# Layer 1 of a two-layer GNN kernel: VectorE operations with at most one SBUF operand, the rest in PSUM

### What does this kernel compute?

```python
def _mlp(h, W, b, gamma, beta):
    h = jax.nn.relu(h @ W + b)
    mu = jnp.mean(h, axis=0)
    var = jnp.mean(jnp.square(h - mu), axis=0)
    return gamma * (h - mu) * jax.lax.rsqrt(var + EPS) + beta
node_feat = _mlp(x, W_node, b_node, g_node, beta_node)
edge_feat = _mlp(edge_attr, W_edge, b_edge, g_edge, beta_edge)
message = jnp.concatenate([x[row], x[col], edge_feat], axis=1)
message = _mlp(message, W_msg, b_msg, g_msg, beta_msg)
agg = jax.ops.segment_sum(message, col, num_segments=node_feat.shape[0])
return agg + node_feat
...
h = jnp.maximum(_layernorm(x, axis=-1), 0.0)
x = x + _L0_gnn_ref(h, ...)
h = jnp.maximum(_layernorm(x, axis=-1), 0.0)
x = x + _L1_gnn_ref(h, ...)
```

### What was edited?

The sums read the ReLU's input from PSUM and apply the maximum themselves, the squares are written to PSUM, the scale row stays in PSUM, and the scaled product goes to PSUM (`ps_y`), from which the add reads it. So no VectorE operation of these has two SBUF inputs. To make room in PSUM, the transposes of the nodes (`ps_hT`) have one buffer in place of two. TensorE's node matmul now also waits for VectorE's sum of the group before (`u_added`), and the loads of the feature stage wait for `y_scaled`, not for `y_made`.

```diff
-        a_row = ph.sb("scale_row", [P, C])
...
-        u_sq = k.hold[:, 5 * G * C:6 * G * C].rearrange("p (t c) -> p t c", c=C)
...
-        ps_hT = [ph.ps(f"hT{s}", [P, W]) for s in range(2)]
+        ps_hT = ph.ps("hT", [P, W])
         ps_u = ph.ps("u", [P, G, C])
+        ps_sq = ph.ps("u_squared", [P, G, C])
+        ps_y = (ps_u, ps_sq)
+        a_row = ps_hT[:, 0:C]
...
                 def u_load(y):
                     if y >= 4:
-                        sp.wait_ge(y_made, y - 3)
+                        sp.wait_ge(y_scaled, y - 3)
...
                 def u_sums(t, v):
-                    u = u_at(t, v, 2)
+                    u = u_at(t, v, 1)
...
                     for r, ts in parts:
-                        last = V.tensor_tensor(u_sum[0:r, 0, ts, :], u_sum[0:r, 0, ts, :], u_sb[0:r, u % 3, ts, :], ALU.add)
+                        last = V.scalar_tensor_tensor(u_sum[0:r, 0, ts, :], ps_u[0:r, ts, :], 0.0, u_sum[0:r, 0, ts, :], ALU.max, ALU.add)
                     last.then_inc(u_added, 1)
...
                     for r, ts in parts:
-                        last = V.tensor_tensor(u_sum[0:r, 1, ts, :], u_sum[0:r, 1, ts, :], u_sq[0:r, ts, :], ALU.add)
+                        last = V.tensor_tensor(u_sum[0:r, 1, ts, :], ps_sq[0:r, ts, :], u_sum[0:r, 1, ts, :], ALU.add)
                     last.then_inc(u_added2, 1)
 
                 def scale_u(y):
                     dve.wait_ge(u_in[y % 4], landed(y // 4))
-                    part = node_in[:, y % 4, :, :]
-                    V.tensor_tensor(part, part, a_row[:, :].rearrange("p (o c) -> p o c", o=1).broadcast_to([P, G, C]), ALU.mult).then_inc(y_scaled, 1)
+                    if y >= 2:
+                        dve.wait_ge(y_made, y - 1)
+                    V.tensor_tensor(ps_y[y % 2][:, :, :], node_in[:, y % 4, :, :],
+                                    a_row.rearrange("p (o c) -> p o c", o=1).broadcast_to([P, G, C]), ALU.mult).then_inc(y_scaled, 1)
 
                 def add_u(y):
                     dve.wait_ge(y_scaled, y + 1)
-                    V.tensor_tensor(k.R[:, tiles(y), :], node_in[:, y % 4, :, :], k.R[:, tiles(y), :], ALU.add).then_inc(y_made, 1)
+                    V.tensor_tensor(k.R[:, tiles(y), :], ps_y[y % 2][:, :, :], k.R[:, tiles(y), :], ALU.add).then_inc(y_made, 1)
...
                     dve.wait_ge(row_made, 1)
-                    V.tensor_copy(a_row[:, :], ps_hT[1][:, 0:C]).then_inc(a_made, 1)
-                    dve.wait_ge(a_made, 1)
...
             def _(act):
...
-                        A.copy(h1T[0:C, u % 2, :], ps_hT[u % 2][0:C, :]).then_inc(hT_out, 1)
+                        A.copy(h1T[0:C, u % 2, :], ps_hT[0:C, :]).then_inc(hT_out, 1)
...
                             act.wait_ge(u_out[u % 3], landed(u // 3 - 1))
-                            act.wait_ge(u_added, u - 2)
                         A.activation(u_sb[:, u % 3, :, :], ps_u[:, :, :], ACT.Relu).then_inc(u_relu, 1)
...
-                        A.activation(u_sq, u_sb[:, u % 3, :, :], ACT.Square).then_inc(u_squared, 1)
+                        A.activation(ps_sq[:, :, :], u_sb[:, u % 3, :, :], ACT.Square).then_inc(u_squared, 1)
...
             def _(pe):
...
                         if u >= 1:
                             pe.wait_ge(u_relu, u)
+                            pe.wait_ge(u_added, u)
...
-                        if u >= 2:
-                            pe.wait_ge(hT_out, u - 1)
+                        if u >= 1:
+                            pe.wait_ge(hT_out, u)
                         for j in range(G):
-                            last = T.transpose(ps_hT[u % 2][0:C, j * P:(j + 1) * P], node_in[:, u % 4, j, :], k.ident[:, :])
+                            last = T.transpose(ps_hT[0:C, j * P:(j + 1) * P], node_in[:, u % 4, j, :], k.ident[:, :])
```

More of the change, by code:

```diff
@@ L820, in edge_phase_1 @@
         u_sum = k.hold[:, 3 * G * C:5 * G * C].rearrange("p (v t c) -> p v t c", t=G, c=C)
-        u_sq = k.hold[:, 5 * G * C:6 * G * C].rearrange("p (t c) -> p t c", c=C)
-        h1T = k.hold[0:C1, 6 * G * C:6 * G * C + 2 * W].rearrange("p (v w) -> p v w", w=W)
+        h1T = k.hold[0:C1, 5 * G * C:5 * G * C + 2 * W].rearrange("p (v w) -> p v w", w=W)
         node_in = k.hold[:, NODE_IN:NODE_IN + 4 * G * C].rearrange("p (v t c) -> p v t c", t=G, c=C)
-        assert 6 * G * C + 2 * W <= NODE_IN and NODE_IN + 4 * G * C <= HELD * G * C1
+        assert 5 * G * C + 2 * W <= NODE_IN and NODE_IN + 4 * G * C <= HELD * G * C1
         dst_kept = k.hold[:, 0:ET]
@@ L846, in edge_phase_1 @@
         y_scaled, y_made = ph.sem("y_scaled"), ph.sem("y_made")
-        summed, stat, std_made, row_made, a_made = (ph.sem(n) for n in ("summed", "stat", "std_made", "row_made", "a_made"))
+        summed, stat, std_made, row_made = (ph.sem(n) for n in ("summed", "stat", "std_made", "row_made"))
         tables_made, need_dve, need_pe = (ph.sem(n) for n in ("tables_made", "need_dve", "need_pe"))
@@ L967, in _ @@
                 dve.wait_ge(need_pe, 1)
-                V.reduce_max(top[:, :], ps_hT[0][0:PAIRS, 0:P], AX.X).then_inc(need_dve, 1)
+                V.reduce_max(top[:, :], ps_hT[0:PAIRS, 0:P], AX.X).then_inc(need_dve, 1)
                 dve.wait_ge(need_dve, 3)
@@ L1019, in batch_norm @@
                     dve.wait_ge(summed, 1)
-                    V.tensor_scalar(mean[:, :], ps_hT[0][0:C, 0:2], 1.0 / NODES, None, ALU.mult).then_inc(stat, 1)
+                    V.tensor_scalar(mean[:, :], ps_u[0:C, 0, 0:2], 1.0 / NODES, None, ALU.mult).then_inc(stat, 1)
                     dve.wait_ge(stat, 1)
@@ L1123, in _ @@
                         if m == LIVE:
-                            act.wait_ge(a_made, 1)
+                            act.wait_ge(row_made, 1)
                             for w in range(3):
@@ L1137, in _ @@
                 pe.wait_ge(need_dve, 2)
-                T.transpose(ps_hT[0][0:PAIRS, 0:P], pair_max, k.ident[:, :]).then_inc(need_pe, 1)
+                T.transpose(ps_hT[0:PAIRS, 0:P], pair_max, k.ident[:, :]).then_inc(need_pe, 1)
                 pe.wait_ge(need_dve, 4)
@@ L1189, in _ @@
                         pe.wait_ge(stat, 6)
-                        T.matmul(ps_hT[1][:, 0:C], a_col[:, :], k.ident[0:C, 0:C], start=True, stop=True).then_inc(row_made, 1)
+                        T.matmul(a_row, a_col[:, :], k.ident[0:C, 0:C], start=True, stop=True).then_inc(row_made, 1)
                     node(t, 0)
@@ L1224, in _ @@
                             for j in range(G):
-                                last = T.matmul(ps_hT[0][0:C, v:v + 1], u_sum[:, v, j, :], ones[:, :], start=(j == 0), stop=(j == G - 1))
+                                last = T.matmul(ps_u[0:C, 0, v:v + 1], u_sum[:, v, j, :], ones[:, :], start=(j == 0), stop=(j == G - 1))
                         last.then_inc(summed, 1)
```

### Where does the old version spend its time?

The page is one execution under the profiler, slowest core; times in us unless marked ns, Lnnn a source line. Parts: engine busy times, 40 slices in busy tenths (PEclk is TensorE's granted clock), DMA queues, the critical chain, the costliest instruction groups (busy, mean ns, idle before and its releaser), DMA issues. The chain is left out here.

```text
span 2139.4 us, 30047 instructions
## 1 busy us (share of the span) xinstructions
PE 1415.7 (66%) x7082; PEld 1098.3 (51%) x7082; DVE 1041.4 (49%) x4072; ACT 673.6 (31%) x1524; POOL 1529.6 (71%) x1291
## 2 busy tenths in 40 slices
PE   1866666666665188778588787877534445775991
PEld 0655555555555055555467676765322223445991
DVE  3555555555554299999545333433534441322430
ACT  1222222222221078788555433432000001111440
POOL 4488888888885577767558788877888887764334
PEclk9999555555555599999789777776666666886995
DMA  8755554444543355555467665654544443325992
GB/s 310 244 109 108 108 108 108 108 108 108 109 108 54 62 187 192 196 196 198 136 171 190 139 143 137 146 140 95 134 116 102 110 112 64 82 59 148 314 281 35
DMA packets 211616, 298.28 MB, mean 139 GB/s; under 512 B 82980, under 2 KB 146084, under 8 KB 211528
## 3 DMA queue, kind: packets, MB, share of 16 engines
q1 hardware_dynamic: 129208, 229.62, 33.7%
q0 software_dynamic: 75264, 48.33, 17.1%
q10 hardware_dynamic: 7056, 19.27, 2.4%
HBM read 171.26 MB, written 125.84 MB: 139 GB/s over the span
## 5 line engine op out<-in xcount | busy, mean ns | idle before, releaser
L345 POOL DMA_INDIRECT agg<-e_tot,e_scatter_idx x196 | 315.6, 1610 | 113.2 <-issue 59.5
L790 POOL DMA_INDIRECT agg<-layer_tot,all_scatter_row x144 | 294.0, 2042 | 73.8 <-issue 42.2
L331 POOL DMA_INDIRECT e_xs<-in_x,e_gather_idx x196 | 219.7, 1121 | 75.9 <-issue 54.0
L514 PE MATMUL e_ps_pre<-layer_w_e,e_eaT 97*128 97x96 f32 x392 | 129.2, 433 | 206.2 <-ACT e_h L478 180.1
L936 POOL DMA_INDIRECT e_h_src<-h,all_src_row x196 | 210.8, 1075 | 59.9 <-issue 57.8
L936 POOL DMA_INDIRECT e_h_dst<-h,all_dst_row x196 | 193.8, 989 | 59.8 <-issue 52.1
L514 PEld LDWEIGHTS e_ps_pre<-layer_w_e,e_eaT 97*128 97x128 f32 x392 | 104.9, 328 | 220.2 <-ACT e_h L478 164.9
L531 PEld LDWEIGHTS e_ps_tot<-e_msg,e_same_dst 128*128 128x128 f32 x784 | 171.0, 330 | 75.8 <-issue 68.5
L1054 DVE COPY e_h_dstT<-e_ps_dT 96x512 f32<-96x512 f32 x49 | 33.6, 687 | 326.9 <-PE e_ps_dT L1148 326.9
L1166 PE MATMUL e_ps_u<-all_w_node,layer_hold 97*128 97x96 f32 x784 | 136.6, 331 | 76.9 <-ACT layer_hold L1091 76.2
L531 PE MATMUL e_ps_tot<-e_msg,e_same_dst 128*128 128x96 f32 x784 | 182.5, 427 | 3.9 <-DVE e_same_dst L419 3.9
(11 more groups left out here) (161 smaller groups left out, 3383.7 us busy)
## 6 DMA issues: line engine op xcount, KB each, us to landing
e_dst_row<-in_dst_row SPq DMA_DIRECT2D x98, 256.0 KB, 3.4
agg<-n_zero SPq DMA_DIRECT2D x49, 388.0 KB, 3.0
f_agg<-agg SPq DMA_DIRECT2D x49, 388.0 KB, 4.9
agg<-e_zero SPq DMA_DIRECT2D x32, 591.0 KB, 8.0
all_x<-in_x SPq DMA_DIRECT2D x49, 384.0 KB, 3.6
n_agg<-agg SPq DMA_DIRECT2D x98, 192.0 KB, 2.4
h<-n_h SPq DMA_DIRECT2D x98, 192.0 KB, 1.9
layer_hold<-h SPq DMA_DIRECT2D x98, 192.0 KB, 2.7
```

What stands on the lines that cost most here:

```text
L331: pool.indirect_dma_start(out=xs[:, s, j, :], out_offset=None, in_=xrows, in_offset=bass.IndirectOffsetOnAxis(ap=gidx[:, s, j:j + 1], axis ...
L345: pool.indirect_dma_start(out=aggrows, out_offset=bass.IndirectOffsetOnAxis(ap=sidx[:, t.slot(6), j:j + 1], axis=0), in_=tot[:, t.slot(6), ...
L514: T.matmul(ps_pre[s][:, j, :], eaT[:, s, j * P:(j + 1) * P], k.w_e0[:, :], start=True, stop=False)
L790: pool.indirect_dma_start(out=aggrows, out_offset=bass.IndirectOffsetOnAxis(ap=k.scatter_row[:, g * G + j:g * G + j + 1], axis=0), in_=tot ...
```

### How fast was the old version?

| | |
|---|---|
| median of 3 runs | 2138.54 us (2134.43 to 2140.14) |
| the profiled execution: its time, its span | 2141.41 us, 2139.4 us |
| mean granted TensorE clock | 0.74 |
| busy: PE, DVE, ACT, POOL | 66%, 49%, 31%, 71% |
| layer 1's edge phase, from about | 1100 us to 1945 us of the span |

### What happened to the run time?

The kernel now needs 3.3% less time.

The changed kernel takes 2067.76 us (median of 4 runs, 2062.24 to 2071.74) where the kernel before takes 2137.11 us (median of 4 runs): a ratio of 0.9673, 95% interval 0.9644 to 0.9703, so about 70 us faster. The profiled span fell from 2139.4 to 2068.4 us.

The account below looks back on a forecast made before the run. GpSimd's stream of indirect DMAs was taken to bound layer 1; 67 to 73 us from the feature stage and 5 to 10 us from the node stage, with TensorE's added wait just fitting, summed to about -76 us: 2062 us, range 2045 to 2095.

Parts of the forecast that it names:

- GpSimd's stream bounds the stages: Layer 1: GpSimd's indirect DMAs bound it, busy 264 of 330 us in the node stage, 237 of 280 in the feature stage.
- the feature stage gives back 5.5 to 6 us a step, 67 to 73 us: Feature stage: removing VectorE's hold on GpSimd saves about 5.5 to 6 us in each of 12.25 steps, 67 to 73 us.
- The node stage gives back 5 to 10 us: Node stage: sums run in short pairs, so some 0.3 us a step comes back, 5 to 10 us over 25 steps.
- TensorE's new wait for the sum adds 3 to 4 us a step and fits into 5.5 us of slack: Node stage: TensorE's matmul waits for VectorE's sum, 3 to 4 us a step; ScalarE's 5.5 us of waits should just cover it.
- The same wait in the opening: Layer 1 before its first scatter: the prediction gave no separate term or size for TensorE's wait here.
- Nothing changes in the tail: Tail of scatters at the end of layer 1: nothing is gained there.

### Why was the prediction right in its sum, and the step that it missed?

The kernel became 70 us faster (2137.11 to 2067.76 us, ratio 0.9673, interval 0.9644 to 0.9703), where 76 us were forecast (2062 us). In what follows the opening is the time from GpSimd's first gather of layer 1 to its first scatter; behind it come the node stage and then the feature stage.

**The main cause.** VectorE operations that read both inputs from SBUF held up GpSimd's indirect DMAs, and GpSimd's gapless stream of these was what bounded layer 1 from its first scatter to the end of the feature stage. In the feature stage a scatter that needs 1.6 us took 6.6 us under a run of multiplies and adds, and twelve groups of edges took 285.1 us of GpSimd's stream; with one SBUF input per operation they take 216.7 us. With that stage's part of the change alone (scale row and product in PSUM, and the loads' earlier wait), all else as before, the kernel's ratio was 0.9702 (interval 0.9685 to 0.9719), the whole gain. With only the scale row put back into SBUF, so that the multiply has two SBUF inputs while its output stays in PSUM, these groups took 231.3 us, the kernel took 0.8% more, and a stretched scatter ended 1.44 us behind a pair of multiplies, with adds of one SBUF input running over it. That is a fifth of the stage's 68.4 us. No run put the second SBUF input of the adds back by itself, so for the rest the cause is read from the traces: in the kernel before a stretched gather ended 0.89 us behind such adds, and with one SBUF input adds that write the same `x` hold nothing. So it is the second SBUF input, not the output to SBUF and not the amount of VectorE work: VectorE's operations took 0.55 us before and after.

The Trainium skill, page "SBUF — State Buffer", section "Who interferes with whom", has that an instruction of VectorE with at most one SBUF input, outside its two-port modes, doesn't contend with GpSimd, and that one with two SBUF inputs contends with GpSimd instructions that read SBUF. This case's traces agree: 6.59 us against 1.58 to 1.63 us for a scatter (four scatters of the changed kernel took 2.2 us; they are told of at the end). The same section tells of a probe in which `tensor_copy` seemed to stall a DMA and `tensor_tensor` didn't; for the indirect DMAs of this kernel the measurement is the opposite, and it decides.

**Point by point.**

- *GpSimd's stream bounds the stages, and the feature stage gives back 5.5 to 6 us a step, 67 to 73 us.* Right: 68.4 us over 12 groups of edges, 5.7 us each.
- *The node stage gives back 5 to 10 us.* Too low: 14.1 us over 20 groups, 0.7 us each. The forecast took 0.3 us a step; measured over the same instructions of both kernels, a step fell from 18.6 to 17.9 us. In the trace of before, 38 of the stage's 240 instructions were stretched (scatters over 1.7 us, gathers over 1.1 us), by some 14 us together: a short pair of sums holds an instruction for less time than a run of the feature stage does, but the pairs held more of them than was allowed for.
- *TensorE's new wait for the sum adds 3 to 4 us a step and fits into 5.5 us of slack.* Right in the steady state, at the upper end. ScalarE's waits for landed scatters, 88.8 us in 300 us before, are gone; between 1150 and 1450 us it handled 71 groups of nodes, so a step of four takes it 300 / 71 x 4 = 16.9 us, against GpSimd's 17.9. About 1 us a step is left of the slack. With the single transpose buffer but without the wait it handled 67 groups and waited 82.7 us for scatters, so by estimate a step took it 300 / 67 x 4 - 82.7 / 67 x 4 = 13.0 us, and the wait adds 3.9.
- *The same wait in the opening.* This is the step that failed: the sum had no term for it. Before the first scatter GpSimd runs out of gathers and waits for the first summed group of edges, which comes through fifteen groups of nodes on TensorE, ScalarE and VectorE. There the wait isn't hidden, and the opening grew from 61.5 to 74.7 us, +13.2 us. With the first sum read from SBUF again and the wait gone, it was 61.9 us.
- *Nothing changes in the tail.* Right: 339.9 and 341.2 us.

Against the missing 13.2 us stand 4 to 9 us more in the node stage than forecast, and 3.1 us by which layer 0, which the change doesn't touch, ended earlier in the trace of the changed kernel. That the sum came out closer than its terms is luck. With the sums' part of the change alone the two nearly cancelled: a ratio of 0.9997 (interval 0.9983 to 1.001), with an opening of 72.7 us and a node stage of 358.0 us.

The wait can be read in the timeline. TensorE's node matmuls in the opening, before:

```profile
1089.41 1.10 PE L1166 MATMUL e_ps_u<-all_w_node,layer_hold 97*128 97x96 f32 x8 [1.15 <-ACT layer_hold L1091]
1092.11 1.10 PE L1166 MATMUL e_ps_u<-all_w_node,layer_hold 97*128 97x96 f32 x8 [1.15 <-ACT layer_hold L1091]
```

And after:

```profile
1088.03 1.10 PE L1167 MATMUL e_ps_u<-all_w_node,layer_hold 97*128 97x96 f32 x8 [0.40 <-DVE layer_hold L993]
1091.31 1.10 PE L1167 MATMUL e_ps_u<-all_w_node,layer_hold 97*128 97x96 f32 x8 [1.75 <-DVE layer_hold L993]
1094.60 1.99 PE L1167 MATMUL e_ps_u<-all_w_node,layer_hold 97*128 97x96 f32 x8 [1.75 <-DVE layer_hold L993]
```

The releaser changed from ScalarE's ReLU (L1091) to VectorE's sum (L993), and a group of nodes takes 3.28 us in place of 2.70: the sum's 0.56 us, put into a ring that nothing hides before the first scatter. Earlier in the opening, with TensorE at the 1.2 GHz level in both kernels (granted clock 0.50 up to 1084 us), a group takes 4.59 us in place of 4.00. Over the 14 intervals between the fifteen groups that makes about 8 of the 13.2 us, by estimate.

The other 5 us go with TensorE's clock. From 1084 us to the first scatter, before and after; the third figure from the end is the granted clock:

```profile
1084.00:1107.80 23.80, 20.11 (x136) 16.63 (x136) 13.12 (x28) 13.86 (x28) 7.23 (x8) 0.94 0.60 178
1084.00:1118.00 34.00, 27.73 (x139) 22.93 (x139) 13.02 (x28) 13.82 (x28) 3.82 (x5) 0.70 0.39 123
```

Before, all seven node matmuls of this stretch took 1.02 to 1.10 us, the 2.4 GHz level. After, three of seven took 1.99 or 2.00 us, as at the 1.2 GHz level; the first of them is the one at 1094.60 us, and TensorE had stood idle for 1.75 us ahead of it and of the one before, where it stood idle for 1.15 us before the change. Over the whole opening the three kernels with the wait were granted 0.59 to 0.63 and the three without it 0.67. So in these six executions a wait put into this ring went with its own length and, on top, a lower clock.

### What carries over to other kernels?

When GpSimd issues the DMAs that bound a kernel, look at its longest instructions beside VectorE's timeline: a DMA of 6.6 us where its like take 1.6, ending a fixed time behind a run of VectorE operations, is a hold, and moving one of the two SBUF inputs into PSUM removes it at no cost in VectorE's time. Do it where the runs are long and back to back (68 us here). Where they are short, take the operands that can move without a new wait: here the sums' half as a whole was worth nothing, but the second sum alone, moved without TensorE's wait, brought the kernel from 2065.49 us (feature stage's part alone) to 2053.09 us. A wait that fits into a stage's slack is still paid in full in the opening, before the bounding engine has its work, so the opening needs its own term in the sum, with a look at TensorE's granted clock there.

### What did the runs show of the hardware that was not expected?

The hold isn't for one operation. In the kernel before, a run of several VectorE operations with hardly a gap kept one scatter waiting for all of it (6.59 us, five of them waiting), though the run also had compares with one SBUF tensor input in it. When the multiplies alone had two SBUF inputs, the scatter came through behind the pair, and the next pair, 0.84 us later and in the scatter's last 0.6 us, did not hold it. There 0.84 us of adds between two pairs were enough to let it go; in the kernel before, 0.98 us of compares between adds and multiplies with two SBUF inputs were not.

A small rest stays in the changed kernel: in four of the twelve feature groups one scatter takes 2.2 us in place of 1.6, in a stretch in which VectorE's compares run; the rows of one such case:

```profile
1547.40 2.21 POOL L790 DMA_INDIRECT agg<-layer_tot,all_scatter_row  x1 [0.30 <-issue]
...
1548.66 1.12 DVE L1042 TENSOR_SCALAR e_same_dst<-e_dst_row,all_dst_f 128x256 f32<-128x256 int32 x4
```

In six other groups a scatter that stands to the compares in the same way (one starting at 1584.24 us, with the compares from 1585.43) took 1.63 to 1.70 us. In the kernel whose multiplies alone had two SBUF inputs, the six stretched scatters with compares in their later part ended 2.05 to 2.07 us behind the multiplies and not 1.44, the same 0.6 us more. So the compares may be the cause, but no run took them away; in the changed kernel it is worth about 2 us.
